# Graph attention on one core: prologue and last batch of the kernel in a new order

## What was changed

- The queue loads x of batch 1 ahead of the first adj, and x of batch 2 ahead of all adj of batch 1.
- TensorE runs 10 dummy products (was 5) before params, 3 (was 6) behind the product with a, 2 between the two halves of the first transposes, and 4 behind the first g_row.
- ScalarE marks the first edges behind the exponentials of batch 0; the edges of the rest of batch 0 come before the preparation of batch 1.
- VectorE normalises by scalar_tensor_tensor in place of tensor_scalar; in batch 0 the preparation of batches 1 and 2 is put between and behind the rows of weights; in the last batch all three banks are copied before the third row.
- The product with the row sum moves from the third fill of prep to the fill of the score maximum; its drain moves behind the shifted exponential.
- The last batch ends in groups of 3, 3, 1 and 1 target tiles; ScalarE makes the positive part straight from the sums, VectorE the negative one, and four stores take the place of eight. The last tile has a bank of its own.
- VectorE's general path is a loop over the tiles.

```diff
@@ sync
             sp.dma_start(w_all[:, :], params).then_inc(w_loaded, 16)
+            load_x(1)
             sp.dma_start(adj_cols[:, 0, 0:1], adj_turned[0, :, 0:1]).then_inc(adj_head_loaded, 16)
-            load_x(1)
             sp.dma_start(adj_cols[:, 0, 1:2], adj_turned[0, :, 1:2]).then_inc(adj_loaded[0], 16)
             for c in range(1, CHUNKS):
                 load_adj(0, c)
-            load_adj(1, 0)
             load_x(2)
-            for c in range(1, CHUNKS):
+            for c in range(CHUNKS):
                 load_adj(1, c)
@@ scalar
             drain_hT(0, 0)
+            drain_hT(0, 1)
+            widen_hsum(0)
+            for i in range(len(WH_FILLS)):
+                drain_wh(0, i)
+            exp_factors(0)
             act.wait_ge(adj_head_loaded, 16)
             nc.scalar.activation(edges[:, 0], adj_cols[:, 0, 0], ACT.Relu, scale=LARGE).then_inc(head_marked, 1)
-            drain_hT(0, 1)
-            drain_wh(0, 0)
-            widen_hsum(0)
-            drain_wh(0, 1)
-            drain_wh(0, 2)
-            exp_factors(0)
-            drain_sum(0)
             exp_shifted(0)
             act.wait_ge(adj_loaded[0], 16)
             nc.scalar.activation(edges[:, 1], adj_cols[:, 0, 1], ACT.Relu, scale=LARGE).then_inc(edges_ready, 1)
+            mark_edges(0, 1)
+            drain_sum(0)
+            mark_edges(0, 2)
+            mark_edges(0, 3)
             prepare(1)
-            mark_edges(0, 1)
-            mark_edges(0, 2)
@@ scalar, the end
+            for k, (t0, t1) in enumerate(LAST_GROUPS):
+                cols = slice(t0 * D, t1 * D)
+                act.wait_ge(last_rden, k + 1)
+                for i in range(t0, t1):
+                    done = nc.scalar.activation(y[:, i * D:(i + 1) * D], num[:, i, 0:D], ACT.Relu,
+                                                scale=rden[:, i:i + 1])
+                done.then_inc(last_pos, 1)
+                act.wait_ge(last_min, k + 1)
+                nc.scalar.activation(last_e[:, cols], last_e[:, cols], ACT.Exp).then_inc(last_exp, 1)
@@ vector
-                    done = nc.vector.tensor_scalar(xn[:, t * D:(t + 1) * D], x_of(n, t, t + 1),
-                                                   stats[:, n % 2, t, 1:2], rstd[:, t:t + 1], ALU.subtract, ALU.mult)
+                    done = nc.vector.scalar_tensor_tensor(xn[:, t * D:(t + 1) * D], x_of(n, t, t + 1),
+                                                          stats[:, n % 2, t, 1:2], rstd[:, t:t + 1].to_broadcast([P, D]),
+                                                          ALU.subtract, ALU.mult)
...
             row_statistics(1)
+            score_maxima(0)
+            score_shift(0)
+            edge_weights(0, 0)
+            edge_weights(0, 1)
             dve.wait_ge(rstd_ready, 3)
             xn_free(1)
             normalise(1, 0)
-            score_maxima(0)
+            edge_weights(0, 2)
             normalise(1, 1)
-            score_shift(0)
-            for n in range(BATCHES):
+            edge_weights(0, 3)
+            edge_weights(0, 4)
+            row_statistics(2)
+            edge_weights(0, 5)
+            score_maxima(1)
+            edge_weights(0, 6)
+            score_shift(1)
+            edge_weights(0, 7)
+            dve.wait_ge(rstd_ready, 4)
+            xn_free(2)
+            normalise(2, 0)
+            normalise(2, 1)
+            for n in range(1, BATCHES):
                 edge_weights(n, 0)
                 edge_weights(n, 1)
-                if n > 0:
-                    copy_bank(n - 1, 0)
+                copy_bank(n - 1, 0)
+                if n == LAST:
+                    copy_bank(n - 1, 1)
+                    copy_bank(n - 1, 2)
+                    denominators(n - 1)
                 edge_weights(n, 2)
@@ vector, the end
+            average(0)
+            add_row(0, 1)
+            add_exponential(0, last_z, 1)
+            average(1)
+            average(2)
+            average(3)
+            add_exponential(1, last_z_pool, 1)
+            add_row(2, 3)
+            add_exponential(2, last_z, 2)
+            add_row(3, 4)
+            add_exponential(3, last_z, 3)
@@ tensor
-                for k, i in enumerate(LAST_ORDER):
-                    wait(pe, last_copied, k - len(BANKS) + 1)
-                    for jt in range(LAST_STREAMED, TILES):
-                        if k == 0:
-                            pe.wait_ge(weighted, TILES * LAST + jt + 1)
-                        last = product(LAST, i, jt)
+                for k, (t0, t1) in enumerate(LAST_GROUPS):
+                    for i in range(t0, t1):
+                        for jt in range(LAST_STREAMED, TILES):
+                            if i == 0:
+                                pe.wait_ge(weighted, TILES * LAST + jt + 1)
+                            last = product(LAST, i, jt)
                     last.then_inc(last_summed, 1)
...
             pe.wait_ge(ident_ready, 1)
-            warm(5)
+            warm(10)
             pe.wait_ge(w_loaded, 16)
             nc.tensor.matmul(acc[0][:, 0:2], w_rows[:, :], a_cols[:, :], start=True, stop=True).then_inc(a_product, 1)
-            warm(6)
+            warm(3)
             fill_hT(0, 0)
+            warm(2)
             fill_hT(0, 1)
             pe.wait_ge(u_ready, 1)
             for i in range(len(WH_FILLS)):
                 fill_wh(0, i)
             fill_m(0)
             fill_g(0)
+            warm(4)
             for n in range(LAST):
-                fill_hT(n + 1, 0)
-                fill_hT(n + 1, 1)
+                if n > 0:
+                    fill_hT(n + 1, 0)
+                    fill_hT(n + 1, 1)
                 sum_source(n, 0)
                 sum_source(n, 1)
+                if n == 0:
+                    sum_source(n, 2)
+                    fill_hT(n + 1, 0)
+                    fill_hT(n + 1, 1)
+                    sum_source(n, 3)
                 for i in range(len(WH_FILLS)):
                     fill_wh(n + 1, i)
```

More of the change, by code:

```diff
@@ L35, in graph_attention_kernel @@
     FILLS = 5
-    DRAINS = 5
+    DRAINS = 4
     LAST = BATCHES - 1
@@ L39, in graph_attention_kernel @@
     LAST_STREAMED = HT
-    LAST_ORDER = (0, 3, 6, 1, 4, 7, 2, 5)
+    LAST_GROUPS = ((0, 3), (3, 6), (6, 7), (7, 8))
     adj_t = adj.rearrange("b (t p) j -> b p t j", p=P)
@@ L100, in graph_attention_kernel @@
         prep_filled, drained, hsum_ready = sem("prep_filled"), sem("drained"), sem("hsum_ready")
-        m_filled, wh_ready = sem("m_filled"), sem("wh_ready")
+        m_filled, wh_ready, sum_drained = sem("m_filled"), sem("wh_ready"), sem("sum_drained")
         sjmax_ready, m_ready = sem("sjmax_ready"), sem("m_ready")
@@ L110, in graph_attention_kernel @@
         last_summed, last_copied, last_rden = sem("last_summed"), sem("last_copied"), sem("last_rden")
-        last_y, last_neg, last_ey = sem("last_y"), sem("last_neg"), sem("last_ey")
-        last_elu, last_res = sem("last_elu"), sem("last_res")
-        last_stored = sems("last_stored", TILES)
+        last_min, last_exp, last_pos = sem("last_min"), sem("last_exp"), sem("last_pos")
+        last_z, last_z_pool = sem("last_z"), sem("last_z_pool")
+        last_out = sem("last_out")
+        last_stored = sems("last_stored", len(LAST_GROUPS))
         smax_found = sem("smax_found")
@@ L146, in wait, with general_path @@
                 eng.wait_ge(semaphore, count)
-        def general_path(eng, batch, tile, end=None):
+        def general_path(eng, batch, tile, end=None, looped=False, begin=None):
             eng.wait_ge(unsafe_ready, 1)
@@ L151, in general_path @@
             with eng.If(chosen):
+                if begin:
+                    begin()
                 with eng.Fori(0, BATCHES) as n:
@@ L154, in general_path @@
                         batch(n)
-                    for t in range(TILES):
-                        if tile:
+                    if tile and looped:
+                        with eng.Fori(0, TILES) as t:
+                            tile(n, n * TILES + t, t)
+                    elif tile:
+                        for t in range(TILES):
                             tile(n, TILES * n + t, t)
@@ L162, in x_of, with x_row @@
             return xs[:, bass.ds(n, 1), t0 * D:t1 * D].rearrange("p o f -> p (o f)")
+        def x_row(n, t):
+            return xs[:, bass.ds(n, 1), bass.ds(t * D, D)].rearrange("p o f -> p (o f)")
         def tiles(ap):
@@ L168, in spread, with bank_of @@
             return ap.unsqueeze(2).to_broadcast([P, n, D])
-        def bank_of(i):
+        def bank_of(i, n):
+            if n == LAST and i == TILES - 1:
+                return prep[1][:, 0:NW]
             return acc[i // 3][:, (i % 3) * NW:(i % 3 + 1) * NW]
@@ L206, in _ @@
                     store(n - 1)
-            for k, i in enumerate(LAST_ORDER):
-                cols = slice(i * D, (i + 1) * D)
-                sp.wait_ge(last_res, k + 1)
-                sp.dma_start(out[LAST, :, i], last[:, cols]).then_inc(last_stored[i], 16)
```

(134 more changed lines are left out.)

## What the kernel has to compute

```python
h = jnp.maximum(_layernorm(x, axis=-1), 0.0)            # x: (8, 1024, 128) float32
Wh = jnp.einsum('bni,oi->bno', h, W)
si, sj = Wh @ a1, Wh @ a2
e = jax.nn.leaky_relu(si[:, :, None] + sj[:, None, :], negative_slope=0.2)
attention = jnp.where(adj > 0, e, NEG_INF)              # adj: (8, 1024, 1024) int32
attention = jax.nn.softmax(attention, axis=-1)
out = x + jax.nn.elu(jnp.einsum('bij,bjo->bio', attention, Wh))
```

## Where the time went without the edit

| what | value |
|---|---|
| time, median of 3 runs | 169.29 us (169.04 to 169.91) |
| the profiled execution: its own time, its span | 170.28 us, 168.5 us |
| TensorE busy (matmul) | 154.3 us, 92% |
| VectorE busy | 142.3 us, 84% |
| ScalarE busy | 108.1 us, 64% |
| GpSimd busy | 63.1 us, 37% |
| the chain that ended last | PE 71%, DVE 16%, ACT 4%, DMA 2% of the span |

### Profiler output for the unedited kernel

How to read it: one execution, slowest core, us unless ns; L and a number is a source line. 1 busy time by engine, 2 the same in 40 slices (tenths; PEclk the granted TensorE clock), 3 DMA queues, 4 the chain that set the end, 5 groups by cost and what they waited for, 6 DMA issues and landing times.

```text
span 168.5 us, 3361 instructions
## 1 busy us (share of the span) xinstructions
PE 154.3 (92%) x1329; PEld 152.0 (90%) x1329; DVE 142.3 (84%) x264; ACT 108.1 (64%) x161; POOL 63.1 (37%) x50
## 2 busy tenths in 40 slices
PE   5688996999999999999999999999999999999920
PEld 5677996999999999999999999999999999899920
DVE  1756499799998999899989999899989538999980
ACT  3066999955965698486875597459748877050560
POOL 2431330405345164608062524525453116143441
PEclk9999999999999999999999999999999999999995
DMA  5999999999972999099925996299503000300321
GB/s 156 372 427 424 426 416 417 417 418 421 417 319 99 356 428 375 12 309 422 428 89 187 383 424 259 109 350 420 247 0 124 4 0 2 124 4 0 140 82 41
DMA packets 8371, 42.33 MB, mean 251 GB/s; under 512 B 928, under 2 KB 2080, under 8 KB 4384
## 3 DMA queue, kind: packets, MB, share of 16 engines
q1 hardware_dynamic: 8352, 42.08, 62.5%
HBM read 37.88 MB, written 4.19 MB: 250 GB/s over the span
## 4 chain that ended last, share of the span: by engine, by line
PE 71%; DVE 16%; ACT 4%; DMA 2%; issue 2%; SPq 0%; POOLq 0%; POOL 0%
PE acc L646 53%; DVE weights L464 7%; PE prep L623 7%; PE g_row L641 4%; PE prep L612 4%; DMA w_all<-in_params 2%; DVE y L543 2%; PE acc L681 2%; ACT hT L288 1%; DVE xn L438 1%; DVE num L539 1%; ACT edges L327 1%; PE prep L627 1%; DVE hT L549 1%; DVE stats L422 1%
## 5 line engine op out<-in xcount | busy, mean ns | idle before, releaser
L646 PE MATMUL acc<-v,weights 128*128 128x129 f32 x1024 | 119.7, 275 | 0.9 <-DVE weights L464 0.5
L646 PEld LDWEIGHTS acc<-v,weights 128*128 128x128 f32 x1024 | 117.0, 192 | 1.7 <-DVE weights L464 0.7
L464 DVE SCALAR_TENSOR_TENSOR weights<-g_row,q_col,edges 128x1024 f32<-128x1024 f32 x64 | 79.4, 1275 | 7.3 <-PE g_row L641 5.0
L327 ACT ACTIVATE edges<-adj_cols 128x2048 bf16<-128x2048 int32 x31 | 58.8, 1906 | 25.5 <-DVE weights L464 25.5
L236 POOL TENSOR_TENSOR v<-wh,b_col 128x1032 f32<-128x1032 f32 (+2 forms) x9 | 15.4, 1720 | 36.9 <-ACT b_col L321 36.9
L231 POOL TENSOR_TENSOR rstd<-var,neg_half 128x8 f32<-128x8 f32 (+1 forms) x9 | 13.5, 1503 | 40.0 <-DVE var L427 40.0
L438 DVE TENSOR_SCALAR xn<-xs,stats,rstd 128x128 f32<-128x128 f32 x64 | 22.8, 418 | 2.1 <-POOL rstd L231 2.1
L248 POOL TENSOR_TENSOR res<-ey,xs 128x1024 f32<-128x1024 f32 x7 | 16.5, 2356 | 12.8 <-DVE ey L483 12.8
L623 PE MATMUL prep<-w_all,hT 128*128 128x130 f32 x128 | 15.9, 276 | 0.5 <-ACT hT L288 0.5
L623 PEld LDWEIGHTS prep<-w_all,hT 128*128 128x128 f32 x128 | 15.0, 191 | 1.1 <-ACT hT L288 0.7
L242 POOL TENSOR_TENSOR y<-num,rden 128x1024 f32<-128x1024 f32 x7 | 13.3, 1897 | 7.0 <-DVE rden L479 7.0
(11 more groups left out here) (46 smaller groups left out, 67.8 us busy)
## 6 DMA issues: line engine op xcount, KB each, us to landing
adj_cols<-in_adj_turned SPq DMA_DIRECT2D x31, 1024.0 KB, 12.6
xs<-in_x SPq DMA_DIRECT2D x7, 512.0 KB, 5.7
out<-res SPq DMA_DIRECT2D x7, 512.0 KB, 3.0
adj_cols<-in_adj_turned SPq DMA_DIRECT2D x2, 512.0 KB, 6.0
xs<-in_x SPq DMA_DIRECT2D x2, 256.0 KB, 2.9
out<-xn SPq DMA_DIRECT2D x8, 64.0 KB, 1.6
w_all<-in_params SPq DMA_DIRECT2D x1, 129.0 KB, 4.1
```

The lines of the kernel that those rows point to most:

```text
L327: nc.scalar.activation(edges[:, 2 * c:2 * c + 2], adj_cols[:, slot], ACT.Relu, scale=LARGE).then_inc(edges_ready, 1)
L464: nc.vector.scalar_tensor_tensor(weights[:, jt], g_row[:, :], q_col[:, n % 2, jt:jt + 1], edges[:, jt], ALU.max, ALU.min).then_inc(weighte ...
L646: return nc.tensor.matmul(bank_of(i), weights[:, jt, i * P:(i + 1) * P], v[:, n % 2, jt], start=jt == 0 and i % 3 == 0, stop=jt == TILES - ...
```

## Timing with the edit

The edit saved 1.4% of the run time.

The changed kernel took 167.67 us (median of 4 runs, 167.21 to 167.86) against 169.43 us before (4 runs): a ratio of 0.9863, with an interval of 0.9823 to 0.9903. The recorded ratio is not the quotient of these two medians, which is 0.990. So the change is faster by 1.8 us by the medians and by some 2.3 us by the ratio; either is far less than the forecast (163.9 us), and the time lies outside its range.

What follows compares the result with a forecast made beforehand. TensorE, never pausing mid-kernel, was taken as the bound, so only batch 0's start and the end could gain: 169.3 - 3.8 - 1.9 = 163.6 us, plus 0.3 us for new waits, gave 163.9 us, between 161.8 and 166.3.

Steps and rivals of the forecast that it cites:

- the sign: Whole kernel: predicted faster, chance 0.92; within 0.5% 0.04, slower 0.04.
- Dummy products hold the first transposes back; about 2 us: Start of batch 0: with dummy products moved into the wait for params, transposes begin some 2 us sooner.
- Edges marked first; batch 0 ends 3.8 us sooner: Batch 0: third row of weights starts near 16.5 us instead of 20.69; batch 0 ends 3.8 us sooner.
- What comes after keeps its length: After batch 0: TensorE never pauses mid-kernel, so the 3.8 us head start is kept whole.
- 0.3 us for new waits: Whole kernel: allowance of 0.3 us added to the 163.6 us sum for waits the change might create.
- TensorE's last products freed of waits, 0.7 us: Last batch: freed of waits for copied banks, TensorE ends some 0.7 us sooner.
- 2.4 us instead of 3.6 us behind the last product: Kernel's end: grouped end needs about 2.4 us behind TensorE's last product; the old end ran from 161.19 to 164.80 us.
- the 1.9 us that I gave it: Kernel's end: TensorE's earlier finish and the shorter grouped end together save 1.9 us.
- the slower outcome that I named: Dummy products stay at 243 ns or more, groups of three leave VectorE work at the end: about 170.5 us, chance 0.04.

## Review

### Why the prediction had the sign and the start right, and the gain too high

The main cause of the small gain (1.8 us by the medians, forecast 5.4 us): the new start brings TensorE 4.2 us ahead by the end of batch 0, and 2.3 us of that are given back at once. The change moved the eight normalisations of batch 2 on VectorE from between the rows of weights of batch 0 to behind the last of them. There they run exactly while GpSimd makes v of batch 1; one of the eight stands still, 2.00 us instead of 0.34, and the first weights of batch 1 are late. With GpSimd's v held back until they are done, and nothing else changed, the kernel took 165.73 us, a ratio of 0.973 to the kernel before against 0.986 for the change as it is. With the banks of batch 0 copied ahead of the third weights as well it took 164.96 us (0.969), and the six batches in the middle again took what they took before, 108.9 us.

- **Dummy products hold the first transposes back; about 2 us.** Right. The transposes began at 6.79 us instead of 9.00. With the old dummy products put back into the changed kernel the first weights came 2.1 us later in the trace. The time rose by 3.7 us to 171.38 us (median of four), of which the 2.1 us are explained; three of the four runs had a lower mean clock for a reason that no run shows. Pace of TensorE, windows of the kernel before and, below, after (busy us, records, clock, DMA share, GB/s):

```profile
6.00:7.00 1.00, 1.00 (x5) 1.00 1.05 406
7.00:8.00 1.00, 1.00 (x7) 1.00 1.00 406
8.00:9.00 1.00, 1.00 (x7) 1.00 1.10 442
```

```profile
3.00:4.00 1.00, 1.00 (x7) 1.00 0.84 264
4.00:5.00 1.00, 1.00 (x8) 1.00 0.97 327
5.00:6.00 1.00, 1.00 (x11) 1.00 1.04 393
```

  Before, TensorE paused for 1.75 us until params came and still ran 7 records a us at 9 us; after, it ran without a pause from 1.60 us and reached 11 a us by 6 us, two of them the short ones of the product with a. By the dummy products alone it is twelve records in 2.91 us before and eight in 1.06 us after, behind the first g_row. The granted clock reads 1.00, the 2.4 GHz level, in all six rows, so it is the pace that shows the two rates and not that column. The Trainium skill, page "TensorE: Matmul & The Clock Gate", Part 1, says that TensorE starts at half its clock and that sustained activity releases it; the paces agree, the column does not.
- **Edges marked first; batch 0 ends 3.8 us sooner.** Right: the third weights began at 16.11 us (16.5 forecast), and batch 0 ended 4.2 us sooner.
- **"What comes after keeps its length."** This is the step that failed. I read TensorE's unbroken work in the middle and took it that any head start would be kept. But that head start has to be kept by VectorE too, which was busy for 19.1 of 20 us there, and I put no price on the normalisations that the change itself moves. Between the last weights of batch 0 and the first of batch 1 they take 2.18 us alone and 3.84 us against GpSimd. The head start was cut by 2.28 us: 1.66 us by the collision, which ended when GpSimd was held back, and 0.60 us by the late copies of the banks, which ended when they were put ahead of the third weights. I had allowed 0.3 us for new waits. No run put the normalisations back between the rows of batch 0, so what their old place would have kept is open.
- **TensorE's last products freed of waits, 0.7 us.** About right: 0.93 us by the trace.
- **2.4 us instead of 3.6 us behind the last product.** Mis-sized: 3.43 us. The old stall of 1.68 us went, but VectorE has 11 operations behind the last product, as many as before, and is busy for 3.08 us of the time; the groups of three put the second group's last step there. One of the 11 takes 0.56 instead of 0.29 us beside an addition of GpSimd. That this order causes the rest is read from the trace, and no run tried another. With the old end put back the kernel took 169.06 us, so the new end is worth 1.1 us by the traces and 1.5 us by the times, instead of the 1.9 us that I gave it.

The sum by the traces is 4.16 - 2.28 + 0.93 + 0.18 = 2.99 us. The forecast was 3.8 - 0.3 + 0.7 + 1.2 = 5.4 us, in the same order: batch 0, new waits, the last products, the time behind them. So the entry of batch 1 costs 2.0 us more than I allowed and the time behind the last product 1.0 us; the start and the last products give 0.6 us back. What the median gain of 1.8 us lacks to 3 us lies in the two profiled executions, which stand 1.31 us further apart than the medians; no run explains this spread. Of the slower outcome that I named, half came: the groups of three did leave VectorE a pile of work. The other half, dummy products that stay slow, did not. That the start hangs on them is seen with the old ones put back: the one run that was traced took 169.87 us, about what the kernel before took beside it (170.13 us).

The Trainium skill, page "SBUF — State Buffer", section "Who interferes with whom", says that an operation of VectorE with two SBUF inputs contends with one of GpSimd that reads SBUF, and that whichever comes second blocks fully. The 2001 ns against 343 ns, and the 2.18 us of the same eight once GpSimd was held back, agree. The new normalisation has two such inputs, and it did not escape the stalls that the old one met: over the kernel 64 of them took 22.8 us before and 25.1 us after, with medians of 336 and 341 ns.

### What to carry to other kernels

A head start for the busiest engine lasts only as long as the next busiest can follow: when a prologue is shortened, list what stands on that second engine between the last work of the first stage and the first of the second, and what the other engines do at that very moment. Two operations that never met before the reordering can meet after it, and a wait that holds the less urgent one back can be worth as much as the whole change (here 1.9 us against 1.8 us by the medians). At the end of a kernel, count the operations that are left on one engine behind the last product: here groups of three left 11, as many as single tiles did, since their last steps fall behind it.

### What the hardware showed that was not expected

- scalar_tensor_tensor in place of tensor_scalar did not shorten a normalisation (median 341 against 336 ns) and did not end its stalls beside GpSimd (longest 2.00 us against 1.38 us).
- GpSimd's v stalled a normalisation for 1.66 us, but two rows of weights, also by scalar_tensor_tensor, took 2.47 us beside it and 2.47 us without it.
- Of the four runs with the old dummy products in the new order three had a mean granted clock of 0.976 to 0.977, while all four of the changed kernel had 0.987 to 0.993. The dummy products are not shown to be the cause: all 13 runs of the kernel before, which has the old ones, had 0.983 to 0.992, and with the new ones and the old end two of ten runs had 0.974 and 0.982 and took 170.5 us, against 168.5 to 169.2 us for the other eight.
- The start of one execution differs from that of another by up to 0.6 us (the first g_row at 11.54, 11.60, 11.93 and 12.11 us in four kernels with the same start).
